# Maxima by halves, experts turned in step 0, and the context turned ahead of the next context products in layer 1's cross-attention

### What does this kernel compute?

```python
# layer 0, self-attention
q, k, v = layernorm per head of x @ Wq + bq, x @ Wk + bk, x @ Wv + bv
scores = einsum("bqhd,bkhd->bhqk", q, k) * scale
out = einsum("bhqk,bkhd->bqhd", softmax(scores), v) @ Wo + bo
# layer 0, experts
y_all = einsum("bsd,eod->bseo", x, expert_w) + expert_b
out = y_all[top1] * max(probs)
# layer 1, cross-attention
attn = softmax(einsum("bhqd,bhkd->bhqk", q, k))
z = einsum("bhqk,bhkd->bhqd", attn, v)
out = layernorm(z + decoded) * gamma + beta
```

### Which lines change?

Maxima are reduced, turned and sent in two halves of the query tiles, by four small transfers each, and the second half of a unit's second pass waits for the second half's rows alone. In layer 0 the second pass starts after 24 fills of unit 0, and each unit's second pass takes in fills up to the 28th of the next unit; in the first and last unit they are crowded into the first quarter as far as the unit's own maxima. The load of unit 2 is issued behind unit 0's rows, in both layers. The raw expert weights have a place of their own and are loaded in unit 4 of layer 0's attention; all 8 are turned in step 0 instead of 3, 3 and 2 in steps -2, -1 and 0. In layer 1's cross-attention the context of two tiles back is turned ahead of the context products of one tile back.

```diff
+        RAW_AT = PROB_AT + PR * BANK
+        raw_experts = arena[:, RAW_AT:RAW_AT + 2 * E * D].rearrange("p (e k n) -> p e k n", e=E, k=KD)
...
-            def hilo(u):
-                return mh[u % 2].rearrange("p (c j t) -> p c j t", c=2, j=G)
+            HT = TB // 2
+            HALF_FILLS = sum(1 for f in unit_fills if f[0] < HT)
+
+            def hilo(half):
+                return mh[half].rearrange("p (j c t) -> p c j t", c=2, j=G)
...
-                feed.insert(feed.index((FILL, u, NF - 1)) + (5 if u < NU - 1 else 1), (MAX, u, 0))
+                feed.insert(feed.index((FILL, u, HALF_FILLS - 1)) + 5, (MAX, u, 0))
+                feed.insert(feed.index((FILL, u, NF - 1)) + (5 if u < NU - 1 else 1), (MAX, u, 1))
+            first_due = feed.index((FILL, 1, AHEAD) if causal else (FILL, 0, 24))
             due = []
             for u in range(NU):
-                due.append(feed.index((FILL, u + 2, AHEAD)) if u + 2 < NU else len(feed))
-            first_due = feed.index((FILL, 1, AHEAD))
+                n, f = (u + 2, AHEAD) if causal else (u + 1, NF - 4)
+                due.append(feed.index((FILL, n, f)) if n < NU else len(feed))
+            early = 0.25
+
+            def goal(u, past):
+
+                at0 = due[u - 1] if u else first_due
+                if u in (0, NU - 1) and not causal:
+                    soon = max(at0, feed.index((MAX, u, 1)) + 1)
+                    if past <= early:
+                        return at0 + round((soon - at0) * past / early)
+                    return soon + round((due[u] - soon) * (past - early) / (1 - early))
+                return at0 + round((due[u] - at0) * past)
...
-                        goal = at0 + round((due[u] - at0) * past / WORK)
-                        ring += feed[at:goal]
-                        at = goal
+                        upon = goal(u, past / WORK)
+                        ring += feed[at:upon]
+                        at = upon
...
-                for u in range(1, NST):
-                    load_unit(sp, l, u)
+                load_unit(sp, l, 1)
                 sp.wait_ge(sem(s + "_ones"), NST)
                 for u in range(NU):
 
-                    sp.wait_ge(sem(s + "_red"), entry[MAX, u, 0] + 1)
-                    sp.dma_start(qst[u % NST][KS:KM], mT[u % 2][0:2 * G * TB]).then_inc(sem(s + "_rows"), 16)
-                    if 1 <= u <= NU - NST:
+                    for half in range(2):
+                        sp.wait_ge(sem(s + "_red"), entry[MAX, u, half] + 1)
+                        for j in range(G):
+                            sp.dma_start(qst[u % NST][KS:KM, j, half * BANK:(half + 1) * BANK], mT[half][j * 2 * HT:(j + 1) * 2 * HT]
+                                         ).then_inc(sem(f"{s}_rows{half}"), 16)
+                    if u == 0:
+                        load_unit(sp, l, 2)
+                    elif u <= NU - NST:
                         sp.wait_ge(sem(s + "_pv"), u * NGR)
                         load_unit(sp, l, u - 1 + NST)
                     if l == 0 and u == 2:
                         clear(sp, rows_dram, NS * ROW, "rows_clear")
+                    if l == 0 and u == 4:
+                        for e in range(E):
+                            sp.dma_start(raw_experts[:, e], a["L0_ffn_expert_w"][e].rearrange("(k p) n -> p k n", p=P)
+                                         ).then_inc(sem("x0_we"), 16)
                     if l == 1 and u in (3, 5):
...
-                    pe.wait_ge(sem(s + "_rows"), 16 * (u + 1))
+                    pe.wait_ge(sem(s + "_rows0"), 16 * G * (u + 1))
                     for gi in range(NGR):
+                        if gi == last_of[0] + 1:
+                            first_pass(upto[u][gi * G])
+                            pe.wait_ge(sem(s + "_rows1"), 16 * G * (u + 1))
                         for j in range(G):
...
-                def maximum(u):
-                    dve.wait_ge(sem(s + "_red"), entry[FILL, u, NF - 1] + 1)
-                    dve.tensor_tensor(mx[u % 2], m2[u % 2][:, :, :, 0], m2[u % 2][:, :, :, 1], ALU.max).then_inc(sem(s + "_mx"), 1)
-
-                def high(u):
-                    dve.wait_ge(sem(s + "_mx"), u + 1)
-                    dve.tensor_scalar(hilo(u)[:, 0], mx[u % 2], -1.0, None, ALU.mult).then_inc(sem(s + "_mhi"), 1)
-
-                def low(u):
-                    dve.wait_ge(sem(s + "_mhi"), u + 1)
-                    dve.scalar_tensor_tensor(out=hilo(u)[:, 1], in0=mx[u % 2], scalar=-1.0, in1=hilo(u)[:, 0], op0=ALU.mult,
-                                             op1=ALU.subtract).then_inc(sem(s + "_mh"), 1)
+                def maximum(u, half):
+                    dve.wait_ge(sem(s + "_red"), entry[FILL, u, (HALF_FILLS, NF)[half] - 1] + 1)
+                    t = slice(half * HT, (half + 1) * HT)
+                    dve.tensor_tensor(mx[half][:, :, 0:HT], m2[u % 2][:, :, t, 0], m2[u % 2][:, :, t, 1], ALU.max
+                                      ).then_inc(sem(s + "_mx"), 1)
+
+                def high(u, half):
+                    dve.wait_ge(sem(s + "_mx"), 2 * u + half + 1)
+                    dve.tensor_scalar(hilo(half)[:, 0], mx[half][:, :, 0:HT], -1.0, None, ALU.mult).then_inc(sem(s + "_mhi"), 1)
+
+                def low(u, half):
+                    dve.wait_ge(sem(s + "_mhi"), 2 * u + half + 1)
+                    dve.scalar_tensor_tensor(out=hilo(half)[:, 1], in0=mx[half][:, :, 0:HT], scalar=-1.0, in1=hilo(half)[:, 0],
+                                             op0=ALU.mult, op1=ALU.subtract).then_inc(sem(s + "_mh"), 1)
+
+                steps = (maximum, high, low)
...
-                        if f == 0 and u:
-                            maximum(u - 1)
-                        elif f == 1 and u:
-                            high(u - 1)
-                        elif f == 2 and u:
-                            low(u - 1)
+                        if f < len(steps) and u:
+                            steps[f](u - 1, 1)
+                        elif 0 <= f - HALF_FILLS < len(steps):
+                            steps[f - HALF_FILLS](u, 0)
                         elif (u, f) == (NU - 1, NF - 1):
-                            maximum(u)
-                            high(u)
-                            low(u)
+                            for step in steps:
+                                step(u, 1)
                     elif kind == MAX:
-                        if u >= 2:
-                            dve.wait_ge(sem(s + "_rows"), 16 * (u - 1))
-                        dve.tensor_copy(mT[u % 2][0:2 * G * TB], PS[0:2 * G * TB, 2 * (n % 2), 0:P // 2].bitcast(BF16)
+                        if u:
+                            dve.wait_ge(sem(f"{s}_rows{f}"), 16 * G * u)
+                        dve.tensor_copy(mT[f][0:G * TB], PS[0:G * TB, 2 * (n % 2), 0:P // 2].bitcast(BF16)
                                         ).then_inc(sem(s + "_red"), 1)
                     else:
                         normalize(u, f, n)
...
-            TURNS = (3, 3, 2)
+            TURNS = (0, 0, E)
...
-                sp.wait_ge(sem("kblk"), 4 * B)
-                sp.wait_ge(sem(at + "_red"), NU * (len(fills(False)) + 3))
-                for e in range(E):
-                    sp.dma_start(raw[:, e], a["L0_ffn_expert_w"][e].rearrange("(k p) n -> p k n", p=P)).then_inc(sem(s + "_we"), 16)
+                sp.wait_ge(sem("rows_clear"), ROWS_CLEAR)
+                sp.wait_ge(sem(at + "_red"), NU * (len(fills(False)) + 4))
                 sp.dma_start(bias, a["L0_ffn_expert_b"]).then_inc(sem(s + "_we"), 16)
...
                     if inside(t - 1):
                         turn_weights(t - 1, o, 2)
                         turn_weights(t - 1, o, 3)
-                        context(t - 1, o, (t - 1) // TB)
                     if inside(t - 2):
                         turn_context(t - 2, r)
+                    if inside(t - 1):
+                        context(t - 1, o, (t - 1) // TB)
                     if inside(t - 3) and l == 0:
```

More of the change, by code:

```diff
@@ L858, in attention @@
             mx = [R.f32(G * TB).rearrange("p (j t) -> p j t", j=G) for _ in range(2)]
-            mh = [R.bf16(2 * G * TB) for _ in range(2)]
+            mh = [R.bf16(G * TB) for _ in range(2)]
             mT = [R.bf16(P) for _ in range(2)]
@@ L958, in scores, with turn_maxima @@
                     mm.then_inc(sem(s + "_fill"), 1)
-                def turn_maxima(n, u):
-                    pe.wait_ge(sem(s + "_mh"), u + 1)
-                    pe.transpose(PS[0:2 * G * TB, 2 * (n % 2), 0:P // 2].bitcast(BF16), mh[u % 2], identb
+                def turn_maxima(n, u, half):
+                    pe.wait_ge(sem(s + "_mh"), 2 * u + half + 1)
+                    pe.transpose(PS[0:G * TB, 2 * (n % 2), 0:P // 2].bitcast(BF16), mh[half], identb
                                  ).then_inc(sem(s + "_fill"), 1)
@@ L980, in first_pass @@
                         elif kind == MAX:
-                            turn_maxima(n, u)
```

(11 more changed lines are left out.)

### What did one profiled run look like?

The page is one execution under the profiler, slowest core; times in us unless marked ns, Lnnn a source line. Parts: engine busy times, 40 slices in busy tenths (PEclk is TensorE's granted clock), DMA queues, the critical chain, the costliest instruction groups (busy, mean ns, idle before and its releaser), DMA issues. The chain is left out here.

```text
span 1901.4 us, 27565 instructions
## 1 busy us (share of the span) xinstructions
PE 1543.4 (81%) x8891; PEld 836.8 (44%) x8892; DVE 1226.4 (64%) x4679; ACT 941.4 (50%) x1856; POOL 515.6 (27%) x419
## 2 busy tenths in 40 slices
PE   5858999999973688888877767999987883369997
PEld 3511222222222566666666533333326672136664
DVE  6978887877505999999992446777725567501211
ACT  2823777777663555555544432666673652111211
POOL 1791000000001466555553150111211332240111
PEclk9956999999897899999987876999998996679999
DMA  6293334221010000000000186355402122531110
GB/s 210 82 210 58 45 47 99 41 41 18 26 32 13 1 2 1 1 1 1 1 2 1 34 232 89 46 69 111 90 3 88 15 40 36 202 106 36 45 45 8
DMA packets 112679, 106.01 MB, mean 56 GB/s; under 512 B 45523, under 2 KB 86555, under 8 KB 112542
## 3 DMA queue, kind: packets, MB, share of 16 engines
q1 hardware_dynamic: 107281, 93.83, 23.4%
q0 software_dynamic: 2640, 6.31, 0.9%
q10 hardware_dynamic: 2624, 4.19, 0.7%
HBM read 68.56 MB, written 36.41 MB: 55 GB/s over the span
## 5 line engine op out<-in xcount | busy, mean ns | idle before, releaser
L1113 DVE TENSOR_REDUCE arena<-banks 128x2 f32<-128x1024 f32 (+1 forms) x448 | 481.2, 1107 | 162.2 <-PE banks L954 105.6
L1045 ACT ACTIVATE arena<-banks 128x512 f32<-128x512 f32 (+3 forms) x896 | 440.1, 557 | 188.1 <-PE banks L993 181.5
L954 PE MATMUL banks<-arena 96*128 96x512 bf16 (+3 forms) x896 | 286.4, 397 | 55.3 <-DMA arena<-v 26.8
L993 PE MATMUL banks<-arena 98*128 98x512 bf16 (+3 forms) x896 | 272.4, 364 | 9.3 <-ACT arena L1045 6.8
L1005 PE MATMUL banks<-arena 128*32 128x512 f32 (+3 forms) x1792 | 220.8, 565 | 12.6 <-ACT arena L1045 6.5
L1712 DVE MATCH_REPLACE8 arena<-arena 128x77 f32<-128x77 f32 x1024 | 213.8, 223 | 0.0
L954 PEld LDWEIGHTS banks<-arena 96*128 96x128 bf16 x896 | 80.8, 102 | 238.3 <-DVE arena L1113 137.7
L993 PEld LDWEIGHTS banks<-arena 98*128 98x128 bf16 x896 | 82.5, 98 | 188.5 <-ACT arena L1045 124.4
L1602 POOL TENSOR_SCALAR arena<-arena 128x256 f32<-128x256 f32 x32 | 39.2, 1224 | 449.8 <-DVE arena L1689 449.8
L2498 DVE COPY arena<-banks 128x1024 f32<-128x1024 f32 x23 | 28.2, 1225 | 198.6 <-PE banks L2432 198.6
L1704 DVE MAX8 arena<-arena 128x8 f32<-128x77 f32 x1024 | 149.5, 224 | 0.9
(11 more groups left out here) (279 smaller groups left out, 2465.3 us busy)
## 6 DMA issues: line engine op xcount, KB each, us to landing
arena<-parts SPq DMA_DIRECT2D x192, 128.0 KB, 7.4
parts<-arena SPq DMA_DIRECT2D x24, 512.0 KB, 5.3
arena<-in_L_ffn_W SPq DMA_DIRECT2D x12, 1024.0 KB, 10.9
v<-arena SPq DMA_DIRECT2D x32, 256.0 KB, 2.3
arena<-v SPq DMA_DIRECT2D x16, 512.0 KB, 11.1
arena<-in_L_ffn_W ACTq DMA_DIRECT2D x4, 1024.0 KB, 9.4
arena<-sorted_rows SPq DMA_DIRECT2D x23, 129.0 KB, 2.2
arena<-sorted SPq DMA_DIRECT2D x23, 128.0 KB, 2.1
```

The costliest lines, as they stand in the source:

```text
L954: mm = pe.matmul(bank[:, 0:w], qst[r][0:KS, j, i * P:(i + 1) * P], kst[r][0:KS, j, kb * BANK:kb * BANK + w], start=True, stop=not diag)
L993: pe.matmul(bank, kst[r][0:KM, j, kt * P:(kt + 1) * P], qst[r][0:KM, j, half * BANK + lo:(half + 1) * BANK], start=True, stop=True).then_i ...
L1045: act.activation(prob[:, gi % 2 * G + j, lo:BANK], PS[:, 4 + n % 3, 0:BANK - lo], ACT.Exp, scale=SCALE).then_inc(sem(s + "_exp"), 1)
L1113: dve.tensor_reduce(m2[u % 2][:, 2 * pair:2 * pair + 2, i, kb], PS[:, 2 * (n % 2):2 * (n % 2) + 2, 0:w], AX.X, ALU.max).then_inc(sem(s + " ...
```

### What were the times without the change?

| what | value |
|---|---|
| time, median of 3 runs (lowest, highest) | 1895.42 us (1893.15, 1896.32) |
| profiled execution, its own time | 1903.1 us |
| its span | 1901.4 us |
| PE busy | 1543.4 us, 81% |
| DVE busy | 1226.4 us, 64% |
| ACT busy | 941.4 us, 50% |
| POOL busy | 515.6 us, 27% |
| granted PE clock, mean | 0.91 |

### What was expected?

Three different bounds were priced alone, among them VectorE's reductions, a 95% busy TensorE and a closed POOL, ScalarE and VectorE loop. Terms -10 -9 -6 +3 = -22 us gave 1873 us, range 1859 to 1882.

### Did it help?

The kernel now needs 1.1% less time.

The changed kernel took 1876.05 us, median of 4 runs (1873.71 to 1879.69), beside 1895.87 us for the kernel before (4 runs, 1893.15 to 1898.01). The ratio is 0.9891, 95% interval 0.9874 to 0.9908: about 21 us faster, between 17 and 24. The profiled execution took 1876.15 us, its span is 1874.3 us. The profiled execution of before had taken 1903.1 us, 7 us over its median, so the 27 us between the two spans is more than the change is worth.

A forecast was written before the change was run, and what follows sets the result against it.

The forecast's parts named there:

- Start of layer 0's attention: Layer 0's second pass enters after 24 fills instead of 40, 17 us earlier; moved fills cost TensorE 7 us; net -10 us.
- Experts: Before the first scores: loading experts earlier and turning them in step 0 removes a 5.56 us wait and 2.91 us turns, -9 us.
- Layer 1's load order: Layer 1's attention: unit 2's load goes behind the small row transfer, for which TensorE waits 5.98 us; -6 us.
- One more ring entry in 16 units: Every attention unit gets one more ring entry and three more short VectorE operations: +3 us over 16 units.
- Layer 1's cross-attention: Earlier context turning fills TensorE gaps, 9 us in all, but POOL, ScalarE and VectorE form a gapless 7.42 us loop: 0.

### Why the prediction came out right, and where it was off

The forecast was 1873 us within 1859 to 1882; the measured median is 1876.05. Two parts carry most of the gain. First, the expert weights are loaded during the attention and turned in step 0, behind the first scores: with this part alone on the old kernel the time fell by about 14 us (ratio 0.9925), and DVE's first top-8 came 13.5 us after the attention instead of 27.0. Second, layer 0's second pass starts 18.6 us earlier; with the old schedule put back into the new kernel it lost about 14 us (ratio 0.9967 instead of 0.9891). A third part, the load of unit 2 behind the row transfer, took off about 8 us alone (ratio 0.9958). Against them stand the halves: alone, they made the old kernel about 9 us slower (ratio 1.0045).

- **Start of layer 0's attention, forecast -10 us.** The step took 16 fills (the score tiles of the first pass, reduced by DVE) away from the start at 1.06 us each, 17 us, and let them cost 0.45 us each, 7 us, behind it. The trace of the whole change has 18.6 us won at the start and 9.1 us given back behind it, net -9.5 us, but the halves are in both numbers. Between two kernels that both have the halves and differ in the schedule alone, the start is 20.2 us shorter and the stretch behind it 6.9 us longer. So the mechanism and the 7 us held, and the start was worth 3 us more: 20.2 us over 16 fills is 1.26 us each. That the net of the whole change meets the forecast is luck: the schedule won 13.3 us, and the halves took about 4 of them back, a cost that the forecast had priced elsewhere and too low. Their share in layer 0 would be larger but for a side effect that the forecast didn't have. In the old kernel PE waited 2.12 us for the rows of the last unit and its clock fell to 0.50 for some 10 us; with the halves there is no such wait, and that unit took 44.6 us instead of 49.6.
- **Experts, forecast -9 us.** The mechanism was right and the size too small: 12.4 us in the trace. The forecast took the wait and the first three turns. Moving the loads alone took off 7.3 us, and the turns, all six ahead of the first scores, another 6.2.
- **Layer 1's load order, forecast -6 us.** 5.2 us in the trace of the whole change, and 6.4 with this part alone on the old kernel, kept to the end of the stage.
- **One more ring entry in 16 units, forecast +3 us.** The ring is the fixed order of what PE and DVE hand to each other, and with halves each unit turns its maxima in two entries, not one. This is the term that was mis-sized: with the halves alone the kernel lost about 9 us, even after the last unit of layer 0 had won 5. The step counted the entry and three short operations of DVE. Measured with the halves alone, a unit of layer 0 takes 1.2 us more: PE works 0.35 us more in it, and idles 0.84 us more, with waits of 1.8 us for DVE instead of 1.1 and of 1.2 us for ACT instead of 0.6. A unit of layer 1 takes 0.6 us more, nearly all of it busy time of PE and not a wait, and the last two distances of layer 1 are 2.6 us longer together. Which piece of the halves costs this stays open.
- **Layer 1's cross-attention, forecast 0.** It held in the loop: the tiles take 7.43 us against 7.42, and first to last scores is 110.8 us in either order. POOL, ACT and DVE close a loop without a gap, and a gap of PE that is filled only moves. What was left out is the drain, from the last scores to the last normalised context: 2 us less, which come back when the order alone is put back.

The errors were of opposite sign: too little gain for the start, for the experts and for the drain, about 3, 3 and 2 us, and too little loss for the halves. By luck they nearly cancelled, so the forecast of the total was closer than its terms.

Not settled: by the medians alone the parts sum to more than the whole. Taken singly, halves, experts, load order and schedule give about +9, -14, -8 and -14 us, -27 us in all, against -21 measured. Each has an interval of about 3 to 5 us either way, so the sum has one of about 8, and the difference can be chance. Some of it may be real, since PE's clock falls for different times from kernel to kernel at the end of the attention and behind it. Nor is it known why the way from DVE's first top-8 to layer 1's first fill took 4 us longer in the profiled execution of the kernel before (541.9 us, 537.8 after). The changed kernel with nothing but the cross-attention's order put back has 542.5 us there, so the length doesn't belong to the old code.

### What carries over to other kernels?

An engine with idle time is no free slot: look for a loop through the other engines that has no gap, and if there is one, work moved into the idle time wins only in the drain. When a stage is bound by one engine, ask what stands ahead of its first instruction; here the loads and turns moved from there to earlier or later won 13.5 us, and the stage behind took no longer (388.5 us for 390.3). A small transfer that everything waits for belongs ahead of the big loads of its queue, and splitting a hand-over in two allows an early start at a price for every unit, here 1.2 us of 49.3 in layer 0, so count the units first.

### What did the runs show of the hardware?

A wait of 2.12 us cost more than itself: PE's granted clock went from 1.00 to 0.50 with it, for some 10 us, and the last unit of layer 0 took 49.6 us; in the kernel with the halves alone, which has no such wait, it took 44.6. In two other kernels (the old one with the expert part alone, and with the early loads alone) the same place has a wait of 2.13 us. The clock was low there for about 3 us, and the unit took 47.9 and 48.0 us.

The same clock colours the hand-over to the experts. With the ring schedule put back into the new kernel, the first top-8 came after 19.1 us and not 14.6, with the same work: in its timeline the scores of tile 0 took 4.45 us,

```profile
579.11 4.45 PE L1345 MATMUL banks<-arena 128*128 128x462 f32 x8 [0.81 <-ACT arena L1490]
```

against 2.32 us after the whole change, and the clock over the hand-over was 0.55:

```profile
566.00:588.00 22.00, 16.59 (x42) 11.02 (x43) 4.76 (x31) 5.67 (x13) 3.48 (x4) 0.55 0.01 1
```

With the expert part alone on the old kernel it was 1.00 there, and the first top-8 came after 13.5 us:

```profile
562.00:577.00 15.00, 9.01 (x41) 6.37 (x42) 3.33 (x19) 5.57 (x13) 2.98 (x3) 1.00 0.00 1
```

Over the same hand-over the clock was 0.89 in the new kernel (555 to 570 us, 14.6 us) and 0.80 with its cross-attention's order put back (551 to 568 us, 16.2 us). So with the experts turned in step 0 the hand-over took between 13.5 and 19.1 us, the longer the lower the clock. What decides how long it stays low was not tried.
